# Max pass of a graph network: both halves of the picked minima in one PSUM bank, node numbers for the comparison in the other

## What was changed

The picks of both halves go to bank 4. So before each half TensorE waits until all earlier halves have been added (`4 * q` in place of `4 * (q - 1)`). Bank 5 gets a copy of the node numbers ahead of the pass, and the comparison reads them there. No operation inside the pass is added or removed.

```diff
-        lasts_ready, added, zeroed = sem("lasts_ready"), sem("added"), sem("zeroed")
+        lasts_ready, added, zeroed, iota_ready = sem("lasts_ready"), sem("added"), sem("zeroed"), sem("iota_ready")
+        ps_iota = mem.bank[5][:, 0:P]
...
         @block.vector
         def _(dve):
+            nc.vector.tensor_copy(ps_iota, mem.iota[:, :]).then_inc(iota_ready, 1)
             nc.vector.memset(mem.acc[:, :], 0.0).then_inc(zeroed, 1)
+            dve.wait_ge(iota_ready, 1)
...
-                        nc.vector.tensor_tensor(window, window, mem.bank[4 + k // 4][:, k % 4 * P:(k % 4 + 1) * P],
+                        nc.vector.tensor_tensor(window, window, mem.bank[4][:, k % 4 * P:(k % 4 + 1) * P],
                                                 ALU.add).then_inc(added, 1)
...
-                    mark_targets(nc, mem.iota[:, :], mem.rel_end, lasts[:, (m - 1) % 2, :, :], s - 1).then_inc(lasts_ready, 1)
+                    mark_targets(nc, ps_iota, mem.rel_end, lasts[:, (m - 1) % 2, :, :], s - 1).then_inc(lasts_ready, 1)
...
-                        wait(pe, added, 4 * (q - 1))
+                        wait(pe, added, 4 * q)
                         for k in range(4):
-                            last = nc.tensor.matmul(mem.bank[4 + g][:, k * P:(k + 1) * P], mins[:, slot, k * D:(k + 1) * D],
+                            last = nc.tensor.matmul(mem.bank[4][:, k * P:(k + 1) * P], mins[:, slot, k * D:(k + 1) * D],
                                                     lasts[:, m % 2, 4 * g + k, :], start=True, stop=True)
```

## What the kernel has to compute

```python
diff = x[dst] - x[src]
max_diff = jax.ops.segment_max(diff, dst, num_segments=N)   # = x[dst] - segment_min(x[src])
h = jnp.concatenate([x, max_diff], axis=1)
x = _layernorm(x + jax.nn.relu(h @ W + b))
```

## The kernel as it stood

| | |
|---|---|
| median of three runs | 11666.04 us (11662.93 to 11679.73) |
| profiled execution, its own time | 11669.62 us |
| its span | 11667.8 us |
| busy: TensorE, VectorE, ScalarE, GpSimd | 7559.7, 6694.2, 1746.1, 8538.9 us |
| first and last gather of the max pass start at | 5242.6 and 7398.9 us |
| first and last addition of the max pass start at | 5277.9 and 7420.8 us |
| one addition (L1162, 1664 of them), mean | 0.289 us |

### Profiler output for the unedited kernel

One profiled execution on the slowest core, in us unless ns is written; L12 is line 12 of the kernel. 1 busy time (PEld: TensorE's weight loads), 2 busy tenths in 40 slices (PEclk: granted clock), 3 DMA queues, 4 the chain that ended last, 5 costly groups with the idle time before them and its releaser, 6 DMA issues. The chain is left out here.

```text
span 11667.8 us, 151311 instructions
## 1 busy us (share of the span) xinstructions
PE 7559.7 (65%) x30901; PEld 5574.1 (48%) x30902; DVE 6694.2 (57%) x14322; ACT 1746.1 (15%) x4100; POOL 8538.9 (73%) x8330
## 2 busy tenths in 40 slices
PE   5677666666466666656666666566666666666665
PEld 4565555555344444435555555444444434444443
DVE  7888888888744444445666666533333333444444
ACT  0111111111233333331111111000000000000000
POOL 4777777777377777767777777677777767777776
PEclk8888888888555555557777777655555555555555
DMA  5323333333333333332333333222222222222222
GB/s 155 86 84 86 86 85 86 85 86 86 106 87 92 93 93 92 93 86 78 89 89 89 89 89 90 62 60 62 63 62 63 63 58 60 66 66 67 65 66 65
DMA packets 797147, 940.91 MB, mean 81 GB/s; under 512 B 341083, under 2 KB 579461, under 8 KB 796806
## 3 DMA queue, kind: packets, MB, share of 16 engines
q0 software_dynamic: 292864, 654.84, 21.1%
q1 hardware_dynamic: 437302, 250.89, 7.7%
q10 hardware_dynamic: 66640, 32.13, 1.0%
HBM read 845.16 MB, written 59.34 MB: 78 GB/s over the span
## 5 line engine op out<-in xcount | busy, mean ns | idle before, releaser
L364 POOL DMA_INDIRECT c_rows<-rows,idx x3328 | 3144.1, 945 | 1098.5 <-issue 957.7
L1102 PE MATMUL bank<-c_onehot,c_rows 128*128 128x128 f32 x6656 | 2612.7, 497 | 1481.0 <-DMA c_rows<-rows,idx 1320.4
L1064 DVE TENSOR_TENSOR acc<-acc,bank 128x128 f32 x4992 | 1442.6, 289 | 3514.8 <-PE bank L1102 3008.3
L1102 PEld LDWEIGHTS bank<-c_onehot,c_rows 128*128 128x128 f32 x6656 | 1665.7, 311 | 2434.7 <-DMA c_rows<-rows,idx 1876.9
L364 POOL DMA_INDIRECT kv<-kv_rows,idx x1664 | 2162.3, 1299 | 788.4 <-issue 491.7
L364 POOL DMA_INDIRECT w_rows<-rows,idx x1664 | 1570.0, 944 | 681.0 <-issue 504.7
L364 POOL DMA_INDIRECT m_rows<-rows,idx x1664 | 1650.5, 992 | 535.0 <-issue 480.6
L1102 PE MATMUL bank<-w_onehot,w_scaled 128*128 128x128 f32 x3328 | 1288.7, 499 | 788.4 <-ACT w_scaled L1078 739.1
L1102 PEld LDWEIGHTS bank<-w_onehot,w_scaled 128*128 128x128 f32 x3328 | 832.7, 312 | 1248.9 <-ACT w_scaled L1078 1196.3
L1195 PE MATMUL bank<-ident,m_rows 128*128 128x128 f32 x1664 | 469.6, 329 | 744.7 <-DMA m_rows<-rows,idx 742.3
L1078 ACT ACTIVATE w_scaled<-w_rows,w_weight 128x128 f32<-128x128 f32 x1664 | 666.4, 401 | 1376.8 <-DMA w_rows<-rows,idx 945.2
(11 more groups left out here) (175 smaller groups left out, 7808.2 us busy)
## 6 DMA issues: line engine op xcount, KB each, us to landing
w_a<-in_attr SPq DMA_DIRECT2D x208, 256.0 KB
m_resets<-start_pos SPq DMA_DIRECT2D x208, 256.0 KB
c_rows<-rows,idx POOLq DMA_INDIRECT x3328, 2.5
kv<-kv_rows,idx POOLq DMA_INDIRECT x1664, 3.5
w_rows<-rows,idx POOLq DMA_INDIRECT x1664, 2.5
m_rows<-rows,idx POOLq DMA_INDIRECT x1664, 2.5
idx<-in_src_tiles SPq DMA_DIRECT2D x1040, 4.0 KB
q_win<-q_rows SPq DMA_DIRECT2D x208, 64.0 KB
```

The source lines that it names most:

```text
L364: pool.indirect_dma_start(ring[:, slot, :], None, table, bass.IndirectOffsetOnAxis(ap=mem.idx[:, slot:slot + 1], axis=0)).then_inc(mem.gat ...
L1064: nc.vector.tensor_tensor(window, window, mem.bank[bank][:, k % 4 * P:(k % 4 + 1) * P], ALU.add).then_inc(added, 1)
L1102: nc.tensor.matmul(mem.bank[bank][:, k % 4 * P:(k % 4 + 1) * P], source, onehot[:, m % 2, k, :], start=True, stop=True).then_inc(sums_read ...
```

## Forecast, written ahead of the run

The loop between VectorE and TensorE was to bound the max pass: 6.76 + 0.9 + 0.8 + 1.56 + 0.3 gives 10.3 us a batch against 10.36, -12 us before uneven pair steps; forecast 11670 us, range 11600 to 11760.

## Measured

The kernel now needs 0.65% more time.

The changed kernel took 11743.03 us (median of four runs, 11731.24 to 11762.58) against 11669.14 us before (also four runs), a ratio of 1.0065 with an interval of 1.0053 to 1.0078: slower by 74 us. The profiled execution has a span of 11729.4 us, against 11667.8 before.

What follows compares the result with a forecast made beforehand.

Steps and rivals of the forecast that it cites:

- The gain from the node numbers in PSUM: Max pass: faster gathers save about 0.36 us x 208 = 75 us, were GpSimd still the limit.
- the surplus of a gather under the comparison: Max pass: a gather overlapping the comparison from SBUF takes 1.43 us against a 0.945 mean; 0.48 us a batch should go.
- The limit moves to VectorE and TensorE, and the gain is eaten: Max pass: the limit moves from GpSimd to the VectorE-TensorE loop at 10.3 us a batch, eating nearly all the gain.
- The newly exposed half of the picks: VectorE's cycle in the max pass: idle during second-half picks, 3.11 / 2 = 1.56 us, with some 0.3 us to hand over.
- the sum of 10.3 us a batch and -12 us: Max pass: VectorE's cycle comes to 10.3 us a batch, so 208 x (10.3 - 10.36) = -12 us.
- other gaps: VectorE's cycle in the max pass: 0.9 us between eight adds, about 0.8 us before adds and between dependent operations.
- its strongest way to the slower side: Second-half picks: TensorE's clock drops after waiting 2 to 4 us; 3.1 us instead of 1.56 in about half the batches, 11800 us.
- its three outcomes: Whole kernel: faster by over 0.2% with chance 0.33, within 0.2% 0.30, slower by over 0.2% 0.37.

Runs made afterwards that it cites:

- the shared bank alone: Against the changed kernel, the comparison reads the node numbers from SBUF again, while both halves of the picks stay in bank 4: 11783.36 us, ratio 1.0097.

## Review

### Why the prediction was right in its mechanism and short in one term

**The main cause.** With one bank for both halves, TensorE may pick the second half of a batch only when the first has been added, and VectorE then has nothing to do until the picks are in: it waited 382.6 us for picks between 5400 and 7300 us, 2.16 us a batch. That lifts the loop between VectorE and TensorE to 10.60 us a batch, over the 10.0 us that GpSimd needs with its faster gathers and over the 10.37 us of the kernel before. With the same bank, the same wait of TensorE and the same work, but VectorE's comparison placed between the two halves (and four buffers for its result in place of two, though VectorE had never waited for one of the two), the kernel took 11595.62 us in place of 11743.03. That shows the exposed handover to be what costs the time, and not the sharing as such. A large part of it is the clock: with twelve extra products a batch on TensorE ahead of the wait and nothing else altered, the kernel took 11615.68 us and the granted clock in the pass rose from 0.77 to 0.92. The two costs overlap, and their shares cannot be added: either remedy alone brings the batch back to about 10.0 us, where GpSimd is the limit or close to it.

**The gain from the node numbers in PSUM: right.** The prediction put it at 75 us, from 10.36 to 10.0 us a batch, if GpSimd stayed the limit. With the numbers in PSUM and the picks in two banks the kernel took 11597.68 us against 11673.98 before, 76 us less, at 10.00 us a batch. The prediction read the surplus of a gather under the comparison from one case as 0.48 us; over the 206 of the pass it is 0.39 us on average, which makes 80 us. The Trainium skill (SBUF — State Buffer, "SBUF: two separate sides") names the mechanism: VectorE and GpSimd share a pair of SBUF ports, held by one of them for a whole instruction, and a VectorE operation with two SBUF inputs is among those that take it, against a GpSimd operation that reads SBUF. The traces agree in one direction: with both inputs of the comparison in SBUF a gather that started beside it took 1.43 us, with one in PSUM 0.94. They do not show the other: of the 208 comparisons of the kernel before, 206 begin while a gather is already under way, and all take their 1.20 us (1.198 to 1.218).

**The limit moves to VectorE and TensorE, and the gain is eaten: right.** TensorE's wait for gathered rows fell from 627.8 to 13.4 us in that stretch, and GpSimd began to wait for its indices instead (6.7 to 137.5 us), in spite of 945 ns a gather in place of 992.

**The newly exposed half of the picks, 1.56 us and 0.3 us to hand over: too small.** This is the step that failed, and with it the sum of 10.3 us a batch and -12 us. Ahead of the second half VectorE waited 2.10 us on average over the 208 batches, in place of 1.86: 1.82 us for the picks and 0.28 to hand over. Between 5400 and 7300 us, where all its waits for picks come to 2.16 us a batch, its cycle was 10.73 us by the additions: 6.71 us busy (1187.61 us over 1417 / 8 additions), those 2.16 us, and 1.86 us of other gaps, for which the prediction had 6.76, 1.86 and 1.7. So this term is 0.3 of the 0.4 us that the sum lacked there. The 1.56 us were half of a run of sixteen pick instructions at mixed clocks (0.60 granted from 6418.5 to 6421.5 us in the kernel before). After the change the clock is no longer mixed in the same way. The first half is picked mostly at 2.4 GHz (1.06 us, granted 1.00, in one batch looked at; 1.15 us on average). The second, the one that VectorE waits for, comes after TensorE has stood idle, and mostly at 1.2 GHz (2.07 us, granted 0.50, in that batch): in 140 of 208 batches it took 2.0 us or more, in 36 it took 1.2 us or less. The prediction named this as its strongest way to the slower side, with 3.1 us for the slow half in about half of the batches and 11800 us. The mechanism was there, in more batches than it said and with 2.08 us and not 3.1: it doubled a figure that already held slow stretches. Its share belonged in the sum.

**The end of the pass: not in the sum.** The last addition starts 41.8 us after the last gather, where it was 21.9. Once the consumers are the slower side they end the pass with a backlog, and that added 20 us to the 46 us from 0.22 us a batch.

So the range of 11600 to 11760 us held 11743.03 us, but it did so by its width: the point of 11670 us is 73 us too low, and the sum behind it came out on the wrong side of the kernel before. What the prediction had right is that the limit moves and the gain is eaten, and that slower was the likeliest of its three outcomes (0.37).

### What to carry to other kernels

When two buffers become one, the consumer is exposed to the producer's time for one fill: price that at the lower clock if the producer is TensorE and has been idle before it, and look for work of the consumer's own that can stand between the two halves; 1.2 us of it were worth 147 us here. A bank freed for a good purpose should be taken where the wait is short: sharing the bank that ScalarE empties in 0.6 us gave the full 76 us, sharing the one that VectorE empties a step later lost 74. A mean granted clock of a stretch (0.77 before and after, between 5400 and 7300 us) says nothing about which instructions get the slow part of it: a first half of the picks took 1.79 us and a second 1.41 there before, 1.11 and 1.85 us after.

### What the runs showed of the hardware beyond that

- More work on TensorE made the kernel faster: with twelve products of no use in each batch, about 2,500 in all and 2.94 us a batch in the cases looked at, it took 127 us less.
- A gather that begins while a VectorE operation with two SBUF inputs runs, and would be done sooner, ends a fixed time after that operation's end, however late in it the gather began. Three such cases, each the comparison (start, length) and the gather that started under it: 6407.82 + 1.20 and 6408.41 + 1.42 us, 6604.60 + 1.20 and 6605.39 + 1.24 us in the kernel before, 6606.22 + 1.20 and 6607.04 + 1.20 us with the shared bank alone. The gather ends 0.81 to 0.83 us after the comparison each time, and in the kernel before all 206 gathers that begin under a comparison end 0.81 to 0.82 us after it. The pair stage does the same: in the kernel with the numbers in PSUM alone, the gather at 6600.89 us took 1.19 us and ended 0.82 us after the bias addition (two SBUF inputs) that ran from 6600.84 to 6601.26 us.
- So what such an operation costs depends on where in it the gather begins. With the shared bank and the numbers in SBUF the gathers began nearer its start: the same comparison cost 0.60 us each time and not 0.39, a gather took 1019 ns on average and 2005 ns at the longest, against 992 and 1607 ns in the kernel before.
- The operand's place changed nothing for VectorE itself: the comparison takes 1.20 us with the numbers in SBUF and in PSUM (1200 and 1198 ns on average).
